# Delta-rule attention and mixture of experts on one core: three ScalarE copies change places, and the key ring goes from five slots to four

### What is the reference?

```python
B, S, D, H, DK, DV, E, F, K = 2, 2048, 128, 4, 128, 32, 8, 448, 2
# attention
q = (x @ Wq).reshape(b, n, H, DK); k = (x @ Wk).reshape(b, n, H, DK)
v = (x @ Wv).reshape(b, n, H, DV); beta = sigmoid(x @ Wb)
k = k * rsqrt(sum(k * k) + 1e-12); q = q * DK ** -0.5
def step(S, inp):                       # scanned over the 2048 positions
    q_t, k_t, v_t, b_t = inp
    pred = einsum('bhk,bhkv->bhv', k_t, S)
    delta = (v_t - pred) * b_t[..., None]
    S = S + k_t[..., :, None] * delta[..., None, :]
    return S, einsum('bhk,bhkv->bhv', q_t, S)
g = (x @ Wg).reshape(b, n, H, DV)
o = o * rsqrt(mean(o * o) + EPS) * norm_w * silu(g)
x = layernorm(x + o.reshape(b, n, H * DV) @ Wo)
# experts: top 2 of 8, capacity 640 for each batch of 2048 tokens
...
expert_out = einsum('ebch,ehm->ebcm', silu(h1) * h3, w2)
x = layernorm(x + einsum('ebcm,bsec->bsm', expert_out, combine_mask))
```

### Which lines change?

The ring of keys has four slots in place of five. In ScalarE's list for a step, the first key-key copy goes ahead of the `z128` copy, the second query copy ahead of the copy of the turned deltas, and the first key copy behind the head norms and `t_diag`.

```diff
-YR, AR, VR = 5, 4, 4
+YR, AR, VR = 4, 4, 4
...
             for p in range(NP + LAST):
+                at(key_key_out, p - 3, 0)
                 at(z128_copy, p - 7)
-                at(key_key_out, p - 3, 0)
                 at(queries_out, p - 6, 0)
                 at(t128_copy, p - 7)
                 at(gate_out, p - 6)
...
                 clear(p, 0)
+                at(queries_out, p - 6, 1)
                 at(deltas_turned, p - 7)
-                at(queries_out, p - 6, 1)
                 at(softmax, p - 8)
...
                 clear(p, 2)
                 if p - 7 == NP - 1:
                     w_high(0, 0, 0)
-                at(keys_out, p - 2, 0)
                 at(head_norms, p - 7)
                 if p - 7 == NP - 1:
                     w_high(0, 0, 1)
                 at(t_diag, p - 6)
                 clear(p, 3)
+                at(keys_out, p - 2, 0)
                 at(keys_out, p - 2, 1)
                 at(x64_diag, p - 6)
                 clear(p, 4)
```

### Where does the old version spend its time?

The page is one execution under the profiler, slowest core; times in us unless marked ns, Lnnn a source line. Parts: engine busy times, 40 slices in busy tenths (PEclk is TensorE's granted clock), DMA queues, the critical chain, the costliest instruction groups (busy, mean ns, idle before and its releaser), DMA issues.

```text
span 519.3 us, 19041 instructions
## 1 busy us (share of the span) xinstructions
PE 467.7 (90%) x7181; PEld 390.2 (75%) x7181; DVE 315.2 (61%) x1209; ACT 327.3 (63%) x905; POOL 291.8 (56%) x445
## 2 busy tenths in 40 slices
PE   5988998999999999899989789999999999999900
PEld 4565676777778777676767589999999999999900
DVE  4434466668787787767868836455546445555345
ACT  2554686878898878778667715555555555555463
POOL 3054706827568474772753440767677677767652
PEclk9997998999999999999999998999999999999965
DMA  3357683454444624346041122364454536543376
GB/s 96 28 92 194 184 227 49 70 90 92 77 73 65 114 55 92 56 81 105 20 84 34 38 72 60 45 139 92 73 113 57 112 56 132 109 58 34 32 156 195
DMA packets 148372, 46.10 MB, mean 89 GB/s; under 512 B 107200, under 2 KB 142144, under 8 KB 148288
## 3 DMA queue, kind: packets, MB, share of 16 engines
q1 hardware_dynamic: 133136, 29.86, 29.2%
q0 software_dynamic: 13568, 9.51, 13.0%
q10 hardware_dynamic: 1584, 5.59, 2.8%
HBM read 21.39 MB, written 23.55 MB: 87 GB/s over the span
## 4 chain that ended last, share of the span: by engine, by line
PE 71%; DMA 9%; issue 7%; POOL 4%; DVE 4%; SPq 2%; ACT 2%; DVEq 0%; ACTq 0%; POOLq 0%
PE ps L1014 16%; PE ps L1025 10%; PE ps L740 5%; PE ps L691 4%; PE ps L694 3%; PE ps L747 2%; PE ps L695 2%; PE ps L696 2%; PE ps L771 2%; PE ps L713 2%; PE ps L1040 2%; PE ps L880 2%; PE ps L906 2%; DMA xTs<-x_store 2%; PE ps L810 2%
## 5 line engine op out<-in xcount | busy, mean ns | idle before, releaser
L1794 POOL DMA_INDIRECT x_store<-xk,row x80 | 126.1, 1576 | 67.2 <-ACT xk L1285 47.7
L1613 DVE TENSOR_TENSOR hb<-ps,hs 128x320 f32<-128x320 f32 (+1 forms) x128 | 62.5, 491 | 50.4 <-ACT hs L1277 49.8
L1754 POOL DMA_INDIRECT slots_in<-x,slot x64 | 63.6, 993 | 25.3 <-issue 16.7
L1277 ACT ACTIVATE hs<-ps 128x320 f32<-128x320 f32 (+1 forms) x128 | 55.3, 435 | 33.4 <-PE ps L1014 32.5
L1014 PE MATMUL ps<-xeTh,w13h 128*128 128x320 f32 x224 | 71.1, 318 | 1.0 <-DVE xeTl L1637 1.0
L1014 PE MATMUL ps<-xeTl,w13h 128*128 128x320 f32 x224 | 69.7, 311 | 0.0
L1014 PE MATMUL ps<-xeTh,w13l 128*128 128x320 f32 x224 | 69.7, 311 | 0.0
L1025 PE MATMUL ps<-w2s,hb 128*128 128x128 f32 x512 | 64.8, 279 | 1.1 <-DVE hb L1613 1.1
L1025 PEld LDWEIGHTS ps<-w2s,hb 128*128 128x128 f32 x512 | 60.0, 192 | 3.6 <-DVE hb L1613 1.5
L1767 POOL TENSOR_TENSOR Vk<-V,sq 128x256 f32<-128x256 f32 x16 | 9.8, 613 | 81.8 <-ACT sq L1119 81.7
L1285 ACT ACTIVATE xk<-ps,gs 128x128 f32<-128x128 f32 x80 | 24.2, 365 | 45.0 <-PE ps L1040 35.3
(11 more groups left out here) (218 smaller groups left out, 1144.5 us busy)
## 6 DMA issues: line engine op xcount, KB each, us to landing
slots_in<-zeros ACTq DMA_DIRECT2D x10, 520.0 KB, 3.9
xe<-slots_in SPq DMA_DIRECT2D x15, 325.0 KB, 2.9
w<-w_in SPq DMA_DIRECT2D x6, 448.0 KB, 5.0
xTs<-xT SPq DMA_DIRECT2D x4, 512.0 KB, 5.6
a_diag<-hb SPq DMA_DIRECT2D x64, 32.0 KB
inv<-xs SPq DMA_DIRECT2D x16, 128.0 KB, 2.7
xi<-inv SPq DMA_DIRECT2D x16, 128.0 KB, 3.2
xk<-x SPq DMA_DIRECT2D x8, 256.0 KB, 3.2
```

The lines of the kernel that those rows point to most:

```text
L1277: af(hs[to, s % 4, :], ps[src, HB[fill_of(s) % 5], 0:HALF], ACT.Silu).then_inc(hs_ready, 1)
L1613: v.tensor_tensor(hb[to, par, c, HALF * g:HALF * g + HALF], ps[rows_, at, 0:HALF], hs[rows_, s % 4, :], ALU.mult).then_inc(h_ready, 1)
L1754: g.indirect_dma_start(out=xs_d[:, :], out_offset=bass.IndirectOffsetOnAxis(ap=to, axis=0), in_=x1[:, p % 2, j, k, :], in_offset=None,).th ...
L1794: g.indirect_dma_start(out=x1_d[:, :], in_=ye[:, par, i, :], in_offset=None, out_offset=bass.IndirectOffsetOnAxis(ap=row[:, par, i:i + 1], ...
```

### How fast was the old version?

| | before |
|---|---|
| median of 3 runs | 519.58 us (518.25 to 521.02) |
| profiled execution, its own time | 521.02 us |
| its span in the profile | 519.3 us |
| PE busy | 467.7 us (90%) |
| ACT busy | 327.3 us (63%) |
| DVE busy | 315.2 us (61%) |
| POOL busy | 291.8 us (56%) |
| 120 to 160 us: PE, ACT busy | 40.00, 33.27 us |
| 160 to 200 us: PE, ACT busy | 39.80, 33.61 us |
| 200 to 240 us: PE, ACT busy | 38.38, 31.37 us |
| 240 to 280 us: PE, ACT busy | 36.15, 28.96 us |

### What happened to the run time?

Run time went up by 1.3%.

The changed kernel takes 525.34 us (median of 4 runs, 523.06 to 526.27) against 518.91 us for the kernel before in the same comparison: a ratio of 1.0127, 95% interval 1.008 to 1.0175. It is slower by some 6.4 us.

What follows compares the result with a forecast made beforehand. TensorE was taken to set the attention stage's pace. Half of some 14 steps at 0.5 us and the rest near 0.1 make about 4 us, less some 1 us given back: 3 us slower, 522.5 us, range 517.5 to 526.5.

Steps and rivals of the forecast that it cites:

- The step that sets the size: Attention stage: a tight step, one without slack for ScalarE's later copies, loses about 0.5 us.
- The key copy: First key copy behind t_diag: second key copy shifts some 0.6 us, ending 0.25 us late for the key pair.
- the ring of four: Key ring: the moved copy waits for state_keys four chunks back, done before t_diag ends, so no wait expected.
- The key-key copy: Fills the wait for z_128's matmuls; z_128 copy ends 0.45 us late for w_128, the key pair's 0.25 included.
- The query copy: Second query copy fills the wait for the turned deltas; the deltas' copy ends 0 to 0.15 us late for outputs.
- The steps: Attention stage: half of some 14 full steps lose 0.5 us, the rest near 0.1, about 4 us.
- filled idle time: ScalarE's idle time, filled by moved copies, gives back some 1 us of the loss.
- The way to the other side: Earlier key-key and query copies free PSUM banks, t128 and output copies come sooner: ten steps at 0.4 us, 515.5 us.

### Why was the prediction right, and where its steps failed?

**The side and the range held, the size was half.** The forecast was 522.5 us, 3 us slower, in a range of 517.5 to 526.5, because TensorE sets the pace of the attention stage and ScalarE's moved copies would reach it late. Measured: 525.34 us, ratio 1.0127 (1.008 to 1.0175), some 6.4 us. The step that sets the size, 0.5 us lost in a step without slack, was 0.95 us; the time lies inside the range, 1.2 us below its upper end.

**The main cause.** All three moved copies make TensorE wait in each step, where it had hardly waited for them before: 0.44 us ahead of the key pair (the key-key products, which need the new keys), 0.29 us ahead of `w_128`, 0.22 us ahead of the outputs, and a full step takes 16.55 us in place of 15.60. In the traces each move made alone lengthens exactly its own stretch. The largest is the first key copy behind head norms and t_diag: with that move alone the kernel took 522.85 us against 517.87 (ratio 1.0125); with the key-key copy moved alone it took 520.43 us (1.0058), with the query copy moved alone 518.62 us (1.0026, not clear of noise). The times alone would not share out the loss: the ratio of the key copy alone is as large as that of all three moves, with wide intervals (1.0066 to 1.0185 and 1.008 to 1.0175). The steps do: over the same six steps in the middle the three alone add 2.8, 1.7 and 1.1 us, 5.6 in sum, and the whole change 5.4.

**The key copy: right in mechanism, too small.** The prediction said that the second key copy shifts by one copy and that the key pair starts 0.25 us late. It is 0.44 us. From the end of the head sums ScalarE needs 0.85 us up to the start of t_diag, 1.7 us for t_diag and 1.1 us for two key copies, and another 0.24 us pass until the matmul starts. Counted from the head sums, the second key copy ends 0.20 us after the key pair used to start, close to the 0.25 predicted; the prediction held the copy's end against the key pair's start and left the last 0.24 us out. That the ring of four would not itself hold the copy up was right: with five slots in the new order the kernel took 524.74 us, with four 525.34 us, and each stretch of the step was the same.

**The key-key copy: the step that failed.** The prediction said that it goes into the wait for z_128's matmuls and fills idle time, and that `w_128` is late only because ScalarE as a whole runs late, the lateness of the key pair included. But the copy writes the slot that z_128 of four chunks back reads last, and that is the very z_128 whose end the z copy waits for. So it could not start in the idle time; it began when z_128 ended, and put itself ahead of the z copy. The 0.29 us come on top of the key pair's 0.44. ScalarE as a whole did not run late there: in a step of the changed kernel at 171 us it was idle for 0.28 us just before this copy. The 0.2 us that the prediction gave to this step are near the 0.29 by luck, as they came from a delay that did not exist. With this move alone and five slots in that ring the 0.29 us were gone (1.52 us from z_128 to `w_128`, ratio 0.9989, 0.9947 to 1.0031).

**The query copy: "0 to 0.15 us" was 0.22.** The prediction took the wait ahead of the deltas' copy for time that the query copy can use. TensorE makes the second query products and the turn of the deltas one straight behind the other, so that the copy had to sit out 0.94 us of that wait as well, and then delayed the deltas' copy.

**The steps: their number held, the price of a tight one did not.** The prediction had half of 14 steps lose 0.5 us and the rest near 0.1, and 1 us given back by filled idle time. Six steps of the middle lost 5.4 us, 0.90 each. From the first head sum to the last it is 240.6 us in place of 233.4, +7.3, so the other nine steps lost 1.8 us together; one of them alone lost 1.9 us (15.0 to 16.9 us), the one in which the granted clock of 265 to 280 us was 0.83 in place of 1.00. So outside the middle the steps did absorb the lateness on the whole, as predicted: the step in which z_128 itself had waited for longest went from 17.70 to 17.20 us. This is read from one profiled execution of each kernel, but the single moves point the same way: counted in 14 steps they should have cost 6, 4 and 3 us, and by the medians they cost 5.0, 2.6 and 0.8.

That filled idle time gives anything back did not show: the one move that could be made free of its cost, the key-key copy with five slots in its ring, left the time at 517.56 against 517.87 us. The interval of its ratio does not exclude the 1 us, but none of its stretches is shorter than before.

**The way to the other side** (banks that come free earlier, 515.5 us) did not happen: no stretch of a full step in the middle got shorter, and the time rose.

The Trainium skill, page "Perfetto Trace Analysis", section "Optimization Strategy" under "Identifying Performance Opportunities", says that a gap which repeats on the engine that should be saturated can mean too few buffers for the next tile. By that rule the trace agrees for one of the three gaps: the 0.29 us ahead of `w_128` went away with a fifth slot. For the key pair it does not, 1.00 us with four slots and with five in the key ring; for the outputs no run varied a ring.

### What carries over to other kernels?

Idle time ahead of an instruction is free for another only if that one's own waits, the slot that it overwrites among them, are over before the idle time is. For each move write down when the moved instruction's inputs and its slot are ready, not only how long the engine idles. In a chain that hops between engines, what counts is the distance from the hop in to the hop out (here 3.9 us from the end of the head sums to the key pair through ScalarE, where TensorE's own work between the two had taken 3.5), so a copy that is needed only at the end belongs ahead of the hop in, if its slot is free by then. A ring's depth and the order of the list are one decision: four slots in the key ring showed no cost in the new order, and cost 27 us in the old one.

### What did the runs show that was not expected?

- From the end of a ScalarE copy to the start of the matmul that waits for it, the chain shows 0.24 us for the key pair and 0.14 us for `w_128` and for the outputs. As the gaps that the change opened are 0.22 to 0.44 us, this piece is not small beside them.
- One semaphore wait of a ring can be invisible in the old order: the key-key copy never showed a wait for z_128 before, since the z copy ahead of it had waited for the same matmuls; moved by one place it waited 3.5 us in 10 steps.
- With the ring of four in the old order the steps alternate between 17.8 and 19.4 us, where one length had been expected: z_128 starts 1.4 us after the key pair in one step and 2.7 us in the next. The cause stays open.
